# Second-layer A factors gathered by rank rows and transposed on TensorE, a0 and b0 in one gather

### What does this kernel compute?

```python
def _L0_cond_ref(x, adapter_ids, base_weight, base_bias, lora_A_w, lora_B_w):
    result = jnp.einsum('bsd,od->bso', x, base_weight) + base_bias
    A = lora_A_w[adapter_ids]
    Bw = lora_B_w[adapter_ids]
    h = jnp.einsum('bsd,brd->bsr', x, A)
    return result + jnp.einsum('bsr,bor->bso', h, Bw)
...
def lora_add(base, inp, A, B):                      # second layer, SCALE = 0.5
    Ab = A[layer_idx][lora_indices]
    Bb = B[layer_idx][lora_indices]
    t = jnp.einsum('bri,bni->bnr', Ab, inp)
    return base + jnp.einsum('bor,bnr->bno', Bb, t) * SCALE
gate = lora_add(jnp.einsum('bnh,fh->bnf', x, W_gate), x, A_gate, B_gate)
up = lora_add(jnp.einsum('bnh,fh->bnf', x, W_up), x, A_up, B_up)
act = jax.nn.silu(gate) * up
down = lora_add(jnp.einsum('bnf,hf->bnh', act, W_down), act, A_down, B_down)
...
x = x + _L0_cond_ref(x, itok_B_6_15, ...)           # x: (64, 32, 512)
x = x + _L1_cond_ref(x, ..., itok_B_2_6, 0)
```

### What does the change do?

A of the second layer is gathered by rank rows, like a0: one gather for gate and up (128 rows of 4 KB) and one for down (128 rows of 5.5 KB), in place of eight gathers of 128 rows of 1,216 bytes. TensorE turns the rows, 8 transposes for gate and up and 11 for down, in banks that the FFN uses later; ScalarE and VectorE take the high and low parts straight from PSUM, all of A_down before the loop over j. a0 and b0 come in one gather of 4 KB rows. On TensorE the tiles of w0[1] go ahead of the transposes of a0. The last gather of B no longer waits for the gate weights of j = 3, and SyncE's waits are set to the new gathers.

```diff
@@ -39,7 +39,7 @@
...
 BGU_FIRST = 4
-AW = 2 * KT * R
+AD_CUTS = ((0, 4), (4, 6), (6, 8), (8, J - 2), (J - 2, J))
 WRING = 3
@@ -68,13 +68,12 @@
...
         ident_raw, bias_sb = const_sb[:, 0:P], const_sb[:, P:]
-        rows_sb = sb("rows_sb", [P, 2, 2 + NSEQ], mybir.dt.int32)
-        rank_rows, seq_rows = rows_sb[:, :, 0:2], rows_sb[:, :, 2:]
-        a0_raw = sb("a0_raw", [P, H])
-        a_raw = sb("a_raw", [P, NSEQ, AW + J * R])
-        agu_raw = a_raw[:, :, 0:AW].rearrange("p s (g k r) -> p s g k r", g=2, r=R)
-        ad_raw = a_raw[:, :, AW:].rearrange("p s (j r) -> p s j r", r=R)
-        b0_raw = sb("b0_raw", [P, H])
+        rows_sb = sb("rows_sb", [P, 2, 2], mybir.dt.int32)
+        a_raw = sb("a_raw", [P, 2 * H + J * P])
+        agu_rows = a_raw[:, 0:2 * H].rearrange("p (s h) -> p s h", s=2)
+        ad_rows = a_raw[:, 2 * H:].rearrange("p (j f) -> p j f", f=P)
+        ab0_raw = sb("ab0_raw", [P, 2 * H])
+        a0_raw, b0_raw = ab0_raw[:, 0:H], ab0_raw[:, H:]
         b_raw = sb("b_raw", [P, J * 2 * P + H])
@@ -91,7 +90,10 @@
...
-        ad_parts = [sb(f"ad_parts{i}", [P, 2 * P], F32R) for i in range(RING)]
+        ad_first = sb("ad_first", [P, 4, 2 * P], F32R)
+        a0T_steps = [part[:].rearrange("p k c -> p (k c)").rearrange("p (j c) -> p j c", j=2) for part in (a0T_hi, a0T_lo)]
+        ad_store = [ad_first[:], *a0T_steps, x_hi[:, 1:2], x_hi[:, 2:KT]]
+        ad_parts = [store[:, i] for (first, end), store in zip(AD_CUTS, ad_store) for i in range(end - first)]
         x1_parts = sb("x1_parts", [P, KT, 2, TOK], F32R)
@@ -112,18 +114,24 @@
...
         a0T_bank = gu_bank[0]
+        aguT_bank = gu_bank[1:3]
+        adT_bank = gu_bank
         last_rank_bank = gu_bank[J % GURING]
-        def ad_view(j):
-
-            if j >= FOLDED:
-                parts = ad_parts[j % RING][:].rearrange("p (part q c r) -> p part q c r", part=2, q=NQ, r=R)
-                return parts[:, 0], parts[:, 1]
-            parts = ad_parts[j % RING][:].rearrange("p (q part c r) -> p q part c r", part=2, q=NQ, r=R)
-            return parts[:, :, 0], parts[:, :, 1]
-
-        def ad_source(j):
-            return ad_raw[:, :, j].rearrange("p (q c) r -> p q c r", q=NQ)
+        def ad_view(n, part):
+
+            first, end = AD_CUTS[n]
+            if first >= FOLDED:
+                return ad_store[n].rearrange("p j (part c) -> p j part c", part=2)[:, :, part]
+            return ad_store[n].rearrange("p j (q part c) -> p j q part c", q=NQ, part=2)[:, :, :, part]
+
+        def adT_tile(n):
+
+            first, end = AD_CUTS[n]
+            own = adT_bank[first // 4][:, first % 4 * P:(first % 4 + end - first) * P]
+            if first >= FOLDED:
+                return own.rearrange("p (j c) -> p j c", c=P)
+            return own.rearrange("p (j q c) -> p j q c", j=end - first, q=NQ)
@@ -142,8 +150,8 @@
...
         gate_in, up_in, wd_in = ([sem(f"{n}_in{j}") for j in range(J)] for n in ("gate", "up", "wd"))
-        a0_in, b0_in = sem("a0_in"), sem("b0_in")
-        a_in = [sem(f"a_in{i}") for i in range(NSEQ)]
+        a0_in = sem("a0_in")
+        agu_in, ad_in = sem("agu_in"), sem("ad_in")
         b_in = [sem(f"b_in{c}") for c in range(2)]
@@ -163,7 +171,8 @@
...
         bgu_hi_ready, bgu_lo_ready = sem("bgu_hi_ready"), sem("bgu_lo_ready")
-        ad_hi_ready, ad_lo_ready, ad_used = sem("ad_hi_ready"), sem("ad_lo_ready"), sem("ad_used")
+        aguT_done, adT_done = sem("aguT_done"), sem("adT_done")
+        ad_hi_ready, ad_lo_ready = sem("ad_hi_ready"), sem("ad_lo_ready")
         gu_done = sem("gu_done")
@@ -190,8 +199,12 @@
...
             for n, (j, s, arrived) in enumerate(pieces):
-                if n in (2, 3, 4, 5):
-                    sp.wait_ge(a_in[(2, 4, 6, 7)[n - 2]], 16)
+                if n == 2:
+                    sp.wait_ge(agu_in, 16)
+                if n == 4:
+                    sp.wait_ge(ad_in, 16)
+                if n == 6:
+                    sp.wait_ge(b_in[0], 16)
                 sp.dma_start(ffn_raw[:, j, s], t["ffn"][j, s]).then_inc(arrived, 16)
@@ -206,16 +219,13 @@
...
-            ids0, ids1 = rank_rows[:, 0, 0:1], rank_rows[:, 0, 1:2]
+            ids0, ids1 = rows_sb[:, 0, 0:1], rows_sb[:, 0, 1:2]
+            cut = BGU_FIRST * 2 * P
             pool.wait_ge(row_ready, 1)
-            gather(a0_raw[:], a0_in, t["a0"], ids0)
-            gather(b0_raw[:], b0_in, t["b0"], ids0)
-            pool.wait_ge(row_ready, 2)
-            for i in range(NSEQ):
-                gather(a_raw[:, i], a_in[i], t["a"], seq_rows[:, 0, i:i + 1])
-            cut = BGU_FIRST * 2 * P
+            gather(ab0_raw[:], a0_in, t["ab0"], ids0)
+            gather(a_raw[:, 0:2 * H], agu_in, t["a_gu"], ids1)
+            gather(a_raw[:, 2 * H:], ad_in, t["a_d"], ids1)
             gather(b_raw[:, 0:cut], b_in[0], t["b_first"], ids1)
-            pool.wait_ge(gate_in[3], 16)
             gather(b_raw[:, cut:], b_in[1], t["b_rest"], ids1)
@@ -250,10 +260,14 @@
...
-            def ad_split(j):
-                if j >= RING:
-                    act.wait_ge(ad_used, j - RING + 1)
-                nc.scalar.copy(ad_view(j)[0], ad_source(j)).then_inc(ad_hi_ready, 1)
+            def agu_split(s):
+                act.wait_ge(aguT_done, s + 1)
+                nc.scalar.copy(agu_hi[:, :, :, s].rearrange("p k q c r -> p (k q) (c r)"),
+                               aguT_bank[s][:].rearrange("p (k c) -> p k c", c=QS * R)).then_inc(agu_hi_ready, 1)
+
+            def ad_split(n):
+                act.wait_ge(adT_done, AD_CUTS[n][0] // 4 + 1)
+                nc.scalar.copy(ad_view(n, 0), adT_tile(n)).then_inc(ad_hi_ready, 1)
@@ -289,9 +303,12 @@
...
             w0_split(3)
-            act.wait_ge(b0_in, 16)
-            nc.scalar.copy(bw_hi[:], b0_raw[:]).then_inc(bw_hi_ready, 1)
+            act.wait_ge(a0_in, 16)
+            nc.scalar.copy(bw_hi[:], b0_raw).then_inc(bw_hi_ready, 1)
             t_split(1)
+            agu_split(0)
+            agu_split(1)
+            ad_split(0)
             wgu_split(0, 0)
@@ -300,14 +317,12 @@
...
+            ad_split(1)
+            ad_split(2)
             wgu_split(1, 0)
-            for i in range(NSEQ):
-                act.wait_ge(a_in[i], 16)
-            for q in range(NQ):
-                for s in range(2):
-                    nc.scalar.copy(agu_hi[:, :, q, s].rearrange("p k c r -> p c k r"),
-                                   agu_raw[:, q * QS:(q + 1) * QS, s]).then_inc(agu_hi_ready, 1)
             wgu_split(1, 1)
+            ad_split(3)
+            ad_split(4)
             bgu_split(0)
@@ -319,7 +334,6 @@
...
             bgu_split(2)
-            ad_split(0)
             wd_split(0)
@@ -344,7 +358,6 @@
...
                 if j + 1 < J:
-                    ad_split(j + 1)
                     wd_split(j + 1)
@@ -378,10 +391,15 @@
...
-            def ad_rest(j):
-                dve.wait_ge(ad_hi_ready, j + 1)
-                hi, lo = ad_view(j)
-                rest(lo, ad_source(j), hi).then_inc(ad_lo_ready, 1)
+            def agu_rest(s):
+                dve.wait_ge(agu_hi_ready, s + 1)
+                hi, lo = (a[:, :, :, s].rearrange("p k q c r -> p (k q) (c r)") for a in (agu_hi, agu_lo))
+                rest(lo, aguT_bank[s][:].rearrange("p (k c) -> p k c", c=QS * R), hi).then_inc(agu_lo_ready, 1)
+
+            def ad_rest(n):
+                dve.wait_ge(ad_hi_ready, (1, 3, 3, 5, 5)[n])
+                hi, lo = (ad_view(n, part) for part in range(2))
+                rest(lo, adT_tile(n), hi).then_inc(ad_lo_ready, 1)
@@ -403,9 +421,8 @@
...
             dve.wait_ge(rows_in, 16)
-            for rows, per_adapter in ((rank_rows, R), (seq_rows, P)):
-                nc.vector.scalar_tensor_tensor(rows[:, 0], rows[:, 0], float(per_adapter), rows[:, 1],
-                                               ALU.mult, ALU.add).then_inc(row_ready, 1)
+            nc.vector.scalar_tensor_tensor(rows_sb[:, 0], rows_sb[:, 0], float(R), rows_sb[:, 1],
+                                           ALU.mult, ALU.add).then_inc(row_ready, 1)
@@ -425,12 +442,15 @@
...
             w0_rest(3)
+            dve.wait_ge(bw_hi_ready, 1)
+            rest(bw_lo[:], b0_raw, bw_hi[:]).then_inc(bw_lo_ready, 1)
             dve.wait_ge(rank0_done, 1)
...
             nc.vector.tensor_tensor(t_raw[:], rank_bank[:, 0:TOK], mask_sb, ALU.mult).then_inc(t_raw_ready, 1)
-            dve.wait_ge(bw_hi_ready, 1)
-            rest(bw_lo[:], b0_raw[:], bw_hi[:]).then_inc(bw_lo_ready, 1)
             t_rest(1)
+            agu_rest(0)
+            agu_rest(1)
+            ad_rest(0)
             wgu_rest(0, 0)
@@ -440,14 +460,12 @@
...
+            ad_rest(1)
+            ad_rest(2)
             wgu_rest(1, 0)
-            for q in range(NQ):
-                for s in range(2):
-                    dve.wait_ge(agu_hi_ready, 2 * q + s + 1)
-                    part = (slice(None), slice(None), q, s)
```

(66 more changed lines are left out.)

### What did one profiled run look like?

The page is one execution under the profiler, slowest core; times in us unless marked ns, Lnnn a source line. Parts: engine busy times, 40 slices in busy tenths (PEclk is TensorE's granted clock), DMA queues, the critical chain, the costliest instruction groups (busy, mean ns, idle before and its releaser), DMA issues.

```text
span 89.9 us, 1968 instructions; the slowest of 8 cores (87.1 to 89.9 us)
## 1 busy us (share of the span) xinstructions
PE 77.0 (86%) x600; PEld 75.9 (84%) x600; DVE 52.3 (58%) x118; ACT 45.1 (50%) x109; POOL 12.2 (14%) x16
## 2 busy tenths in 40 slices
PE   0008539997899999999999999999999999999970
PEld 0007439996899999999999999999999999999960
DVE  2122705205889369899999986969194431725330
ACT  0633508103798069668779747666380603533140
POOL 0077778710000400000000000000000000000000
PEclk9999999999999999999999999999999999999999
DMA  0489996997999999999999800000000000000014
GB/s 1 137 233 275 304 309 154 249 272 179 302 282 323 317 304 327 301 291 361 327 333 334 283 19 4 0 0 4 0 7 0 0 0 0 7 0 0 0 73 160
DMA packets 7609, 14.55 MB, mean 162 GB/s; under 512 B 1072, under 2 KB 2096, under 8 KB 7472
## 3 DMA queue, kind: packets, MB, share of 16 engines
q1 hardware_dynamic: 6192, 10.37, 37.0%
q0 software_dynamic: 832, 3.47, 12.3%
q10 hardware_dynamic: 576, 0.59, 2.3%
HBM read 13.91 MB, written 0.52 MB: 160 GB/s over the span
## 4 chain that ended last, share of the span: by engine, by line
PE 85%; issue 5%; DMA 4%; DVE 2%; ACT 1%; SPq 0%; DVEq 0%; ACTq 0%
PE gu_bank L522 45%; PE out_bank L522 30%; PE rank_bank L522 8%; DMA w_raw<-w_first_dram 4%; PE gu_bank L621 1%; DVE bw_lo L362 1%; DVE x_raw L516 1%; DVE t_lo L362 0%; ACT x_hi L278 0%; SPq L181 0%; DVE t_raw L430 0%; ACT wgu_hi L282 0%; DVEq L515 0%; DVEq L429 0%; DVEq L428 0%
## 5 line engine op out<-in xcount | busy, mean ns | idle before, releaser
L522 PE MATMUL gu_bank<-x_parts,wgu_hi 128*128 128x256 f32 x176 | 25.3, 283 | 0.0
L522 PEld LDWEIGHTS gu_bank<-x_parts,wgu_hi 128*128 128x128 f32 x176 | 23.0, 192 | 0.0
L522 PE MATMUL out_bank<-h_parts,wd_hi 128*128 128x256 f32 x88 | 16.4, 283 | 0.0
L362 DVE TENSOR_TENSOR wgu_lo<-ffn_raw,wgu_hi 128x512 fp32r<-128x512 f32 x22 | 15.1, 689 | 0.9
L522 PE MATMUL gu_bank<-x_parts,wgu_lo 128*128 128x256 f32 x88 | 15.1, 283 | 0.0
L522 PEld LDWEIGHTS out_bank<-h_parts,wd_hi 128*128 128x128 f32 x88 | 13.7, 192 | 0.0
L239 ACT CAST wgu_hi<-ffn_raw 128x512 fp32r<-128x512 f32 x22 | 13.3, 615 | 0.0
L522 PEld LDWEIGHTS gu_bank<-x_parts,wgu_lo 128*128 128x128 f32 x88 | 12.6, 192 | 0.0
L522 PE MATMUL out_bank<-h_parts,wd_lo 128*128 128x256 f32 x44 | 12.5, 283 | 0.0
L522 PE MATMUL out_bank<-x_hi,wgu_hi 128*128 128x256 f32 x16 | 4.5, 375 | 7.0 <-ACT x_hi L278 6.6
L390 DVE TENSOR_TENSOR h_raw<-gu_bank,silu_sb 128x256 f32<-128x256 f32 x11 | 4.6, 422 | 9.7 <-ACT silu_sb L262 9.7
(11 more groups left out here) (86 smaller groups left out, 118.9 us busy)
## 6 DMA issues: line engine op xcount, KB each, us to landing
ffn_raw<-ffn_dram SPq DMA_DIRECT2D x33, 256.0 KB, 11.3
w_raw<-w_dram SPq DMA_DIRECT2D x3, 256.0 KB
x_raw<-x_dram ACTq DMA_DIRECT2D x2, 128.0 KB, 3.7
w_raw<-w_first_dram SPq DMA_DIRECT2D x2, 128.0 KB, 4.0
x_raw<-x_dram ACTq DMA_DIRECT2D x1, 256.0 KB
out_dram<-x_raw SPq DMA_DIRECT2D x1, 256.0 KB, 2.3
out_dram<-x_raw SPq DMA_DIRECT2D x2, 128.0 KB, 1.9
a_raw<-a_dram,rows_sb POOLq DMA_INDIRECT x9
```

The lines of the kernel that those rows point to most:

```text
L362: return nc.vector.tensor_tensor(lo, raw, f32(hi), ALU.subtract)
L522: return nc.tensor.matmul(out, w, v, start=start, stop=stop, skip_group_check=True)
```

### How long did it take before?

| what | before |
|---|---|
| median of 3 runs | 91.53 us |
| profiled execution, its time | 91.48 us |
| its span on the slowest core (core 3) | 89.9 us |
| spans of the 8 cores | 87.1 to 89.9 us |
| busy: PE, PEld | 77.0 us (86%), 75.9 us (84%) |
| busy: DVE, ACT, POOL | 52.3 us (58%), 45.1 us (50%), 12.2 us (14%) |
| chain that ended last, by engine | PE 85%, issue 5%, DMA 4%, DVE 2%, ACT 1% |
| gathers (software queue q0) | 832 packets, 3.47 MB, 12.3% of 16 engines |
| plain loads (q1) | 6192 packets, 10.37 MB, 37.0% |

### What was predicted before the run?

TensorE was taken as the bound, so only the FFN's start counted: gains up to 2.3 and 1.9 us, less 2.3 us of transposes and 0.9 us of delays, left 1.1 us; 90.4 us predicted, range 88.9 to 92.3.

### Did it help?

The kernel now needs 3.4% more time.

The changed kernel takes 94.96 us (median of 4 runs, 94.58 to 95.44) against 91.59 us before: a ratio of 1.0345, 95% interval 1.0244 to 1.0447, so slower, where 90.4 us was forecast.

The account below looks back on a forecast made before the run.

Parts of the forecast that it names:

- one rate, 299 GB/s: DMA rate before the first layer's B rows, from which A_down was put to land at about 19 us.
- Its way to the slower side: Before the FFN: A_down lands at 22 us or later, FFN starts near 27 us, kernel 93.3 us; slower by over 2%: 0.07.
- the forecast of about 19 us for its landing: A_down must land before the first layer's B rows, at about 19 us by 299 GB/s.
- the hole ahead of the a0 transposes: TensorE's 2.34 us idle before turning a0; 12 matmuls of w0[1] fill it, removing up to 2.3 us.
- 13.5 forecast: Joint gather of a0 and b0 expected near 13.5 us, 0.6 us after TensorE could use it.
- The 19 added transposes: Added wholly on TensorE's path, 0.12 us each at the fast pace, together 2.3 us.
- The fast pace of the matmuls: First layer: 0.12 us instead of 0.213 us apart, some microseconds earlier; worth up to 1.9 us over 8 identity and 12 rank matmuls.
- A gain of 1.1 us: Gain left at the FFN's start after taking 0.9 us off a best case of about 2 us.
- The forecast's sum: Ahead of the FFN: 4.2 us gain at best against 2.3 us of transposes, less 0.9 us for delays, leaves 1.1 us.

### Why was the prediction wrong?

**The main cause.** The forecast was 90.4 us, the time 94.96 us. The loss against the kernel before comes, within the noise, from one line of the diff: GpSimd's wait for the gate weights of j = 3, which had held back the last gather of B (1.18 MB), is gone. With that wait put back and all the rest of the change kept, the kernel took 1.0006 of the time before (interval 0.9927 to 1.0086) in place of 1.0345. That rests on two of four executions; the other two took 93.71 and 94.10 us, each with one late core. With the wait put back and eight filler matmuls ahead of the a0 transposes, all twelve executions took 90.88 to 91.81 us, 0.9993 of the time before (0.9970 to 1.0017). With that wait alone taken out of the old kernel, it took 1.0278 (1.0228 to 1.0327).

**How it costs, in the changed kernel.** All five gathers are issued by 10.3 us and stand in one queue. From 13.5 to 18 us that queue had 101.4% of the DMA engines' time on the slowest core (packet times overlap a little) and the plain loads 0.4%, although SyncE had begun to issue the first FFN weights at 13.48 us: for 4.2 us they moved nothing. From 18 to 22.9 us they still had to share, 52.6% against 46.7% for the gathers. With the last gather of B held they moved nothing for 2.2 us and then had 94.3% from 18 us on. In the changed kernel the gate weights were used only from 22.88 us and the up weights from 24.31 us. TensorE, done with the first layer and with all transposes at 23.27 us, stood still for 3.00 us (2.63 us in the mean of the cores), and then ran its next matmuls at a granted clock of 0.50. In the means of 8 cores the late start is 2.16 us and the lower clock 1.29 us. Filler matmuls in the wait, with the DMA traffic as it was, gave the second part back (1.15 us a core in the mean), but the time hardly moved: 1.0326 of that before (1.0270 to 1.0382) against 1.0345, as the slowest core was then one that starts late.

**The step that failed.** The prediction named the gathers' bytes and asked when a0 and A_down would land. It never priced the removed wait, nor asked when the first FFN weights would land behind all the gathers. It put one rate, 299 GB/s, to all the bytes and had no term for one queue that holds up the other; that term, put at nothing, measured 3.00 us of idle TensorE on the slowest core, and the lower clock behind it. Its way to the slower side was near: it had TensorE waiting behind B and FFN traffic, but for A_down, and gave it 93.3 us and a chance of 0.07. A_down was in time: its transposes ran at 19.52 us without a wait, against the forecast of about 19 us for its landing. The page "DMA: Bandwidth & Descriptors" of the Trainium skill, section "Queues, rings and completion order", has each DMA engine take turns between its queues, a whole packet at a time, where a packet holds typically 9 to 17 descriptors, each an order to move one run of bytes. The trace agrees in that both queues moved from 18 to 22.9 us. For the time before, it counts 293 rows and pieces against 3, some 18 for each of the 16 engines; whether that was one long turn of the gathers or something else, no run here shows.

**What was right.** The forecast let more of the first layer's tiles fill the hole ahead of the a0 transposes: it shrank from 2.34 us to 1.24 us on the slowest core of each kernel (in the mean from 2.55 to 0.91 us), and a0 was turned at 13.54 us (13.5 forecast). The 19 added transposes cost what was said, 2.3 us in all: 0.79, 1.02 (with a short wait inside) and 0.49 us, 0.11 us each where nothing interrupts them. The fast pace of the matmuls came earlier, at 11.9 us on the slowest core in place of 18.2 us, though on one core not before 17.8 us. Taken together, TensorE was through with its work ahead of the FFN at 23.46 us in the mean, 0.47 us before the old kernel's 23.93 us.

**What was right in sign and too large.** A gain of 1.1 us was forecast for all this. With the last gather of B held there was none to measure. The a0 transposes then start 1.13 us later in the mean than before the change, and on some cores the slow pace of the matmuls goes on behind the hole that is left ahead of them: one core with the pace up early started its FFN at 23.18 us, another on the same die at 25.71 us. Filler matmuls in that hole brought all cores to 23.22 to 24.50 us. From the a0 transposes to the FFN the mean was then 1.41 us shorter than before the change, and the transposes started 1.31 us later, so the two cancel, as the ratio of 0.9993 says. The forecast's sum comes to 0.85 us later (13.5 against 12.65 us) and 1.95 us shorter, which makes up its 1.1 us, so each of the two was missed by about half a microsecond. That the gather of a0 is joined with that of b0 is not the loss: gathered apart in the changed kernel, a0 came 0.57 us earlier and the ratio was 1.0433.

**What stays open.** In the old kernel with the loose gather, part of the loss lies in stops of TensorE inside the first layer (1.05, 1.18 and 0.46 us on one core) for which the profile shows no releaser. The old kernel as it was has them too, up to 1.18 us, long before its last gather goes out; with the gather loose there are more of them (6.92 against 2.43 us over four cores, one execution of each). What is waited for in them was not found. Nor was it found why the plain loads move nothing at first behind a queue of gathers.

### What carries over to other kernels?

A wait ahead of a transfer that nothing needs yet can be what keeps that transfer out of the way of the ones that are needed: when a diff drops such a wait, find the next load that the critical engine wants and ask when it lands behind everything now issued. Put the big late-needed gather behind a semaphore of the early loads. Holding the small one as well, which other loads wait for, brought nothing here: the time was 1.1% over the kernel before (1.0047 to 1.0182). And since the metric is the slowest core, a cost seen on one core is not the gain of taking it away; read all cores first.

### What did the runs show of the hardware?

A queue of gathers that is filled ahead can leave the plain loads nearly nothing: 1.43 MB against 0.01 MB in 4.5 us with five gathers issued by 10.3 us. In the kernel before, where eleven gathers, most of them smaller, were issued between 4.8 and 17.5 us, the two had 35.0% and 47.1% of the time in the same stretch.

A granted clock of 1.00 early in the profile need not be TensorE's clock. On core 6 of the kernel before, the stretch from 12.6 to 18 us is listed with 1.00, yet matmuls of 256 columns stand 0.213 us apart in it up to 17.5 us and 0.12 us apart from there on. The trace's own clock records begin at 17.5 us on that core, at this very change, so the 1.00 ahead of them stands for no record, and the spacing says the 1.2 GHz level. The moment of the change differs between the cores of one execution: from 12.3 to 21.2 us with the last gather of B held, and the cores on which it came last (18.2, 18.3 and 21.2 us) started their FFN last (25.71, 25.70 and 27.57 us).

Eight transposes of 128x128 in float32, one behind the other at the fast pace, start 0.11 us apart, while each is listed as 0.27 us long.
